# Expert stage of a perceiver block: slot tiles handled in pairs, with the combine transposes, mixes and loads placed anew

**Profiler page.** The page is one execution under the profiler, slowest core; times in us unless marked ns, Lnnn a source line. Parts: engine busy times, 40 slices in busy tenths (PEclk is TensorE's granted clock), DMA queues, the critical chain, the costliest instruction groups (busy, mean ns, idle before and its releaser), DMA issues. The chain is left out here.

```text
span 551.2 us, 9406 instructions
## 1 busy us (share of the span) xinstructions
PE 531.2 (96%) x3280; PEld 414.9 (75%) x3280; DVE 361.7 (66%) x736; ACT 363.7 (66%) x1016; POOL 361.6 (66%) x282
## 2 busy tenths in 40 slices
PE   8989899999999999999989898999999999899998
PEld 8767788888888888877756665555655887688897
DVE  2795344556454445454778898698999998698330
ACT  3435856746665775883688887359999895766320
POOL 2765989568685794863758876146465899788500
DMA  8563373774744634247329800400000733978110
GB/s 294 173 229 125 119 278 110 225 274 169 268 159 168 230 116 153 77 114 171 60 86 190 222 1 1 140 15 1 1 1 1 134 96 106 346 238 262 45 49 29
DMA packets 38669, 75.45 MB, mean 137 GB/s; under 512 B 3408, under 2 KB 27360, under 8 KB 37728
## 3 DMA queue, kind: packets, MB, share of 16 engines
q1 hardware_dynamic: 36864, 68.57, 40.6%
q10 hardware_dynamic: 1760, 6.30, 3.2%
HBM read 68.56 MB, written 6.30 MB: 136 GB/s over the span
## 5 line engine op out<-in xcount | busy, mean ns | idle before, releaser
L392 POOL TENSOR_TENSOR ctxT_lo<-front,ctxT_hi 128x1024 fp32r<-128x1024 f32 x32 | 76.7, 2405 | 46.1 <-ACT ctxT_hi L705 46.0
L505 PE MATMUL ps<-ctx_both,pT_hi 128*128 128x512 f32 x256 | 94.0, 408 | 0.0
L397 POOL TENSOR_TENSOR ctx_both<-ctx_in,ctx_both 128x1024 fp32r<-128x1024 f32 x32 | 76.5, 2395 | 14.6 <-ACT ctx_both L710 14.6
L509 PE MATMUL ps<-ctx_both,pT_lo 128*128 128x256 f32 x256 | 71.2, 280 | 0.0
L1823 PE MATMUL ps<-front,turned 128*128 128x512 f32 x128 | 59.7, 593 | 0.3 <-PEq L1035 0.3
L877 DVE TENSOR_SCALAR_CACHE_REDUCE first<-ps,qbk 128x512 f32<-128x512 f32 x32 | 24.0, 750 | 54.2 <-PE ps L487 54.1
L729 ACT CAST pT_hi<-ps 128x512 fp32r<-128x512 f32 x64 | 34.2, 590 | 35.9 <-PE ps L498 35.8
L505 PEld LDWEIGHTS ps<-ctx_both,pT_hi 128*128 128x128 f32 x256 | 48.1, 188 | 10.3
L885 DVE TENSOR_TENSOR pT_lo<-ps,pT_hi 128x512 fp32r<-128x512 f32 x64 | 41.2, 685 | 20.9 <-ACT pT_hi L729 20.8
L482 PE MATMUL ps<-ctxT_hi,qk_hi 128*128 128x512 f32 x128 | 51.6, 403 | 0.6 <-POOL ctxT_lo L392 0.5
L1968 ACT ACTIVATE comb<-comb,cneg 128x64 f32<-128x64 f32 x128 | 51.0, 420 | 0.0
(11 more groups left out here) (263 smaller groups left out, 1438.0 us busy)
## 6 DMA issues: line engine op xcount, KB each, us to landing
front<-in_ctx_turned_dram SPq DMA_DIRECT2D x32, 512.0 KB, 4.6
ctx_in<-in_ctx_dram SPq DMA_DIRECT2D x32, 512.0 KB, 3.5
back<-in_L_ffn_expert_w_dram SPq DMA_DIRECT2D x11, 1024.0 KB, 5.5
turned<-in_L_ffn_expert_w_dram SPq DMA_DIRECT2D x5, 1024.0 KB, 7.0
phi_piece<-in_phi_turned_dram ACTq DMA_DIRECT2D x8, 512.0 KB, 7.2
phi_less_dram<-phi_piece ACTq DMA_DIRECT2D x4, 512.0 KB, 3.5
front<-phi_less_dram SPq DMA_DIRECT2D x1, 2048.0 KB, 14.5
front<-in_L_ffn_expert_b_dram SPq DMA_DIRECT2D x4, 512.0 KB, 9.5
```

Of the source, the lines that this page charges most:

```text
L392: nc.gpsimd.tensor_tensor(ctxT_lo[:, n % RING, :, :], turned_in[:, n % SLOTS, :, :], ctxT_hi[:, n % RING, :, :].bitcast(F32), ALU.subtract ...
L397: nc.gpsimd.tensor_tensor(ctx_both[:, m % RING, :, 1, :], by_tile(m), ctx_both[:, m % RING, :, 0, :].bitcast(F32), ALU.subtract).then_inc( ...
L505: nc.tensor.matmul(pO[q][:], pT_hi[:, c % 2, q, j * P:(j + 1) * P], ctx_both[:, m % RING, j, :, :].rearrange("p k d -> p (k d)"), start=c ...
L509: return nc.tensor.matmul(pO[q][:, 0:D], pT_lo[:, c % 2, q, j * P:(j + 1) * P], ctx_both[:, m % RING, j, 0, :], start=False, stop=c == NCH ...
```

**Starting point.**

| what | before |
|---|---|
| time, median of 3 runs | 551.5 us (551.38 to 552.09) |
| span of the profiled execution | 551.2 us |
| TensorE (PE) busy over the span | 531.2 us, 96% |
| PE busy, 458 to 470 us | 12.00 of 12 us |
| PE busy, 470 to 480 us | 8.96 of 10 us |
| PE busy, 480 to 490 us | 9.60 of 10 us |
| PE busy, 490 to 510 us | 20.00 of 20 us |
| PE busy, 510 to 530 us | 19.24 of 20 us |
| GpSimd busy, 490 to 500 us | 9.70 of 10 us |
| granted TensorE clock, 440 to 551 us | 1.00 |
| one mixing matmul to the next, in a run of them | 0.12 us |
| four combine transposes (one block) | about 0.5 us |
| slot inputs of one slot tile (16 matmul records) | about 3.7 us |

**Computes.**

```python
logits = (einsum('tzd,ed->tze', x, phi_w) + phi_b).reshape(t, z, n, p)   # n = 64 experts, p = 32 slots
D = softmax(logits, axis=3)
C = softmax(logits, axis=2)
X = clip(einsum('tznp,tzd->npd', D, x), -33000.0, 65000.0)
X = tanh(layernorm(X))
Y = einsum('npd,ndH->npH', X, expert_w) + expert_b[:, None, :]
out = x_before + einsum('tznp,npH->tzH', C, Y)
```

**Patch.** The loop goes over 8 pairs of slot tiles. The four transposes of a pair fill one whole PSUM bank, one copy of 512 columns takes them out, the 16 expert matmuls of the pair (32 in the records) go into one bank, and bias, high part and low part are one instruction each for the pair. The two buffers of tanh outputs now hold one pair, and the copied inputs are held for two pairs. The three weight buffers stay; a load now waits for the whole pair that read its buffer. The 24 combine blocks are spread over pairs 2, 3, 6 and 7 (TURNED), and mixing starts at pairs 3 and 4 (Y_FROM). The slot inputs of the last slot tile move from the second step of the loop to pair 2.

```diff
...
             pass
         xc = sb("xc", [P, 2 * KEPT_PAIRS, D])
         xh = sb("xh", [P, 2, D])
-        xhT = sb("xhT", [P, 2, DH, P])
+        xhT = sb("xhT", [P, 2, 2, DH, P])
         power = sb("power3", [P, QT])
         rest_rows = sb("rest_rows", [P, 1])
         sstats = sb("sstats", [P, 2, 6])
...
         psL, psT, psE, psC = bank[0:4], bank[4], bank[6:8], (bank[0], bank[1], bank[5])
         psY = [bank[2 + t // 2][:, t % 2 * HID:(t % 2 + 1) * HID] for t in range(TT // 2)] + [
             bank[t][:, 0:HID] for t in range(TT // 2, TT)]
-        Y_FROM = (6, 7, 8, 9)
+        Y_FROM = (3, 3, 4, 4)
+        TURNED = {2: ((0, 3), (3, 6)), 3: ((6, 8), (8, 16)), 6: ((16, 18), (18, 20)), 7: ((20, 22), (22, 24))}
         def psX(s):
...
             return xc[:, s, :] if s < 2 * KEPT_PAIRS else disp[0][:, (s - 2 * KEPT_PAIRS) * D:(s - 2 * KEPT_PAIRS + 1) * D]
-        def turned_at(s):
-
-            if 4 <= s < 8:
-                return s - 4, 0, LB
-            return (s // 2 - 2, s % 2 * 2, s % 2 * 2 + 2) if 12 <= s else None
+        def turned_at(p):
+
+            return TURNED.get(p, ((0, 0), (0, 0)))
         def turn_bank(c, k):
             return psC[(LB * c + k) % 3 if c < TT - 2 else k % 2]
-        def mixed_until(t, s):
-
-            return max(0, min(4 * (s - Y_FROM[t] + 1), s - 2))
+        def mixed_until(t, p):
+
+            return max(0, min(8 * (p - Y_FROM[t] + 1), 2 * p - 2))
         block = st.enter_context(nc.Block())
...
                              expert_b.rearrange("(k n) h -> n k h", n=EPT)[j:j + 1].broadcast_to([NS, ST, HID])).then_inc(eb_in, 16)
             load(WS - 1)
             for k in range(WS, ST):
-                sp.wait_ge(e_mm, k - WS + 1)
+                sp.wait_ge(e_mm, (k - WS) // 2 + 1)
                 load(k)
             rows = out.rearrange("b (q p) d -> (b q) p d", p=P)
             for t in range(TT):
...
             input_scale(6)
             input_scale(7)
-            def outputs_low(s):
-                pool.wait_ge(yhi_a, s + 1)
-                nc.gpsimd.tensor_tensor(y_lo[:, s, :], mixed[:, s, :], y_hi[:, s, :].bitcast(F32), ALU.subtract).then_inc(ylo_g, 1)
-
-            for s in range(2, ST + 2):
-                outputs_low(s - 2)
-                if 4 <= s < 8:
-                    subtract_combine(SLOTWISE + s // 2, s % 2 * 2, s % 2 * 2 + 2)
-                if 8 <= s < ST:
-                    divide_all(s // 2, s % 2 * 2, s % 2 * 2 + 2)
+            def outputs_low(p):
+                pool.wait_ge(yhi_a, p + 1)
+                nc.gpsimd.tensor_tensor(y_lo[:, 2 * p:2 * p + 2, :], mixed[:, 2 * p:2 * p + 2, :], y_hi[:, 2 * p:2 * p + 2, :].bitcast(F32),
+                                        ALU.subtract).then_inc(ylo_g, 1)
+
+            for p in range(2, PAIRS + 2):
+                outputs_low(p - 2)
+                if p < 4:
+                    subtract_combine(SLOTWISE + p)
+                elif p < PAIRS:
+                    divide_all(p)
         @block.tensor
         def _(pe):
...
                                                    comb[:, c, (4 * k + j) * P:(4 * k + j + 1) * P], ident[:])
                     last.then_inc(cT_mm, 1)
-            def transpose_inputs(s):
-                pe.wait_ge(tanh_a, s + 1)
-                at_least(pe, xT_a, s)
-                for c in range(DH):
-                    last = nc.tensor.transpose(psT[:, c * P:(c + 1) * P], xh[:, s % 2, c * P:(c + 1) * P], ident[:])
+            def transpose_inputs(p):
+                pe.wait_ge(tanh_a, 2 * p + 2)
+                at_least(pe, xT_a, p)
+                for i in range(2):
+                    for c in range(DH):
+                        last = nc.tensor.transpose(psT[:, (DH * i + c) * P:(DH * i + c + 1) * P], xh[:, i, c * P:(c + 1) * P], ident[:])
                 last.then_inc(xT_mm, 1)
-            def experts(s):
-                pe.wait_ge(xT_a, s + 1)
-                pe.wait_ge(w_in[s % WS], 16 * (s // WS + 1))
-                at_least(pe, mixed_v, s - 1)
-                for n in range(EPT):
-                    rows = slice(n * NS, (n + 1) * NS)
-                    for c in range(DH):
-                        last = nc.tensor.matmul(psE[s % 2][rows, 0:HID], xhT[:, s % 2, c, rows], w_exp[s % WS][:, n, c, :],
-                                                start=c == 0, stop=c == 1)
+            def experts(p):
+                pe.wait_ge(xT_a, p + 1)
+                at_least(pe, mixed_v, p - 1)
+                for i in range(2):
+                    s = 2 * p + i
+                    pe.wait_ge(w_in[s % WS], 16 * (s // WS + 1))
+                    for n in range(EPT):
+                        rows = slice(n * NS, (n + 1) * NS)
+                        for c in range(DH):
+                            last = nc.tensor.matmul(psE[p % 2][rows, i * HID:(i + 1) * HID], xhT[:, p % 2, i, c, rows],
+                                                    w_exp[s % WS][:, n, c, :], start=c == 0, stop=c == 1)
                 last.then_inc(e_mm, 1)
+
+            def transpose_blocks(first, end):
+                for block_of in range(first, end):
+                    transpose_combine(block_of // LB, block_of % LB, block_of % LB + 1)
             def mix(t, first, end):
                 for s in range(first, end):
-                    pe.wait_ge(ylo_g, s + 1)
+                    pe.wait_ge(ylo_g, s // 2 + 1)
                     cols = slice(s * P, (s + 1) * P)
                     nc.tensor.matmul(psY[t], comb_hi[t][:, cols], y_hi[:, s, :], start=s == 0 and (t >= TT // 2 or t % 2 == 0),
                                      stop=False, skip_group_check=True)
...
             evicted(pe, NU - 1)
             slot_inputs(EARLY + 4, 0, TT)
             slot_inputs(EARLY + 5, 0, TT)
-            for s in range(ST):
-                if s == 0:
+            for p in range(PAIRS):
+                if p == 0:
                     pe.wait_ge(clip_v, 2)
-                transpose_inputs(s)
-                turn = turned_at(s)
-                if s == 4:
+                transpose_inputs(p)
+                early, late = turned_at(p)
+                if p == 2:
                     pe.wait_ge(clip_v, EARLY + 4)
-                if turn is not None:
-                    transpose_combine(turn[0], turn[1], turn[1] + 2)
-                if 1 <= s <= 2:
-                    pe.wait_ge(clip_v, 2 * s + 4)
-                if s:
-                    experts(s - 1)
-                if s < 2:
-                    slot_inputs(EARLY + 6 + s, 0, TT)
+                transpose_blocks(*early)
+                if p == 1:
+                    pe.wait_ge(clip_v, 6)
+                if p == 2:
+                    pe.wait_ge(clip_v, 8)
+                if p:
+                    experts(p - 1)
+                if p == 0:
+                    slot_inputs(EARLY + 6, 0, TT)
+                if p == 2:
+                    slot_inputs(EARLY + 7, 0, TT)
+                step = max(1, -(-(late[1] - late[0]) // 3)) if p == 3 else late[1] - late[0]
+                turned = late[0]
                 for t in range(TT // 2):
-                    first, end = mixed_until(t, s - 1), mixed_until(t, s)
+                    if p == 3 or t == 1 or p == 2:
+                        transpose_blocks(turned, min(turned + step, late[1]))
+                        turned = min(turned + step, late[1])
+                    first, end = mixed_until(t, p - 1), mixed_until(t, p)
                     if first == 0 and end > 0:
                         pe.wait_ge(clip_v, 14 if t < 2 else ST)
                         pe.wait_ge(cTlo_v, LB * (t + 1))
                     if end > first:
                         mix(t, first, end)
-                    if t == 0 and turn is not None and turn[2] > turn[1] + 2:
-                        transpose_combine(turn[0], turn[1] + 2, turn[2])
-            experts(ST - 1)
+            experts(PAIRS - 1)
             for t in range(TT // 2):
                 if t < 2:
                     transpose_combine(TT - 2, t, t + 1)
-                mix(t, mixed_until(t, ST - 1), ST - 1)
+                mix(t, mixed_until(t, PAIRS - 1), ST - 2)
             for t in range(TT // 2):
-                last = mix(t, ST - 1, ST)
+                last = mix(t, ST - 2, ST)
                 if t % 2:
                     last.then_inc(y_mm, 2)
                     transpose_combine(TT - 2, t // 2 + 2, t // 2 + 3)
...
                     act.wait_ge(cT_mm, LB * c + k + 1)
                     nc.scalar.copy(comb_hi[c][:, k * 512:(k + 1) * 512], turn_bank(c, k)[:]).then_inc(cT_a, 1)
-            def outputs_high(s):
-                act.wait_ge(mixed_v, s + 1)
-                nc.scalar.copy(y_hi[:, s, :], mixed[:, s, :]).then_inc(yhi_a, 1)
+            def outputs_high(p):
+                act.wait_ge(mixed_v, p + 1)
+                nc.scalar.copy(y_hi[:, 2 * p:2 * p + 2, :], mixed[:, 2 * p:2 * p + 2, :]).then_inc(yhi_a, 1)
+
+            def combine_blocks(first, end):
```

(81 more changed lines are left out.)

**Predicted.** TensorE was taken to set the end, busy 531.2 of 551.2 us at a granted clock of 1.00. Waits of 5.3 us against 3.7 us gained made it 1.6 us slower: 553.1 us, range 550.6 to 555.2.

**After the run.** Slower: a run takes 2.0% more time than it did.

The changed kernel takes 563.12 us (562.76 to 563.42) against 551.44 us before: 1.0203 times as long, 95% interval 1.0188 to 1.0217, so 11.7 us slower. Its profiled execution has a span of 561.4 us against 551.2, and a mean granted TensorE clock of 0.991 against 1.000.

A forecast was written before the change was run, and what follows sets the result against it.

The forecast's parts named there:

- three early waits: TensorE at the loop's start: 2.4 us for weights, about 0.9 us for tanh, about 1 us for block pacing in pair 3.
- low parts and loads: Low parts of pair 2 and weight loads of slot tiles 11 and 15 together add about 1 us of waits.
- the gain: Over eight pairs, TensorE saves about 3.5 to 4 us at most; 3.7 us in the sum.
- old waits: TensorE's idle time in the expert loop before the change, about 2.2 us, would mostly go.
- the weights of slot tile 3: Load waits for the whole first pair and lands 5.5 us later; TensorE stands about 2.4 us.
- tanh ahead of pair 3: ScalarE's late slot inputs, high part and 1.70 us tanh pair, beside 1.5 us of blocks: about 0.9 us of waiting.
- the pacing of combine blocks: In pair 3, TensorE waits on combine blocks for about 1 us.
- the hand-overs that it named: VectorE, ScalarE and GpSimd save fixed costs on merged instructions, but off the path except where TensorE waits on them.
- The clock: TensorE's granted clock taken as 1.00; no term for a fall in the sum.
- cheaper transposes and fewer switches: A pair's four transposes cost 0.55 us for 0.62; switches to mixing, 0.22 against 0.12 us, are met half as often.
- The other side: Loads alone land in about 3.5 us, pair 3 finds blocks ready: 1.5 us of waits, 549.5 us; over 0.2% faster 0.23.

**Why the prediction was wrong.**

The forecast was 553.1 us, 1.6 us slower, and the time was 563.1, 11.7 us slower. The direction held; the size failed by a factor of seven. The direction held by luck: with the three early waits that the prediction named, as they came (3.9 us), and the 1 us that it gave to low parts and loads, against the gain as it came out (3.4 us of work and the 2.2 us of old waits), the sum would be 0.7 us faster, an estimate from the traces. What made the kernel slower, longer waits for low parts and the fall of the clock, it did not see.

**The main cause.** The change moved the last slot inputs behind the expert matmuls of pair 1, their statistics on VectorE behind three low parts of combine blocks, and put four subtractions of GpSimd (5.0 us) in one piece between the first and the second low part. GpSimd's list is run in order, so it stood 12.7 us for the scale of those inputs, and TensorE stood 4.11 us for the second low part after 3.9 us of earlier waits. Undoing it in steps, with the pairs kept: slot inputs earlier alone 558.6 us, statistics earlier alone 556.6, both 555.0, subtractions split as well 552.0. So, in this order, 8.2 of the 11.7 us are the two places and 3.0 the undivided subtractions; the 555.0 has an interval of about 1.3 us to either side, so this split is rough, and the sum, 11.2, is firm. With all three placed otherwise, the pairs are level with the kernel before (1.0009, interval 0.9996 to 1.0021).

**Waits in the first four steps: two of three terms right.** The prediction said 2.4 us for the weights of slot tile 3, since its load waits for the whole first pair: 2.27 measured. It said 0.9 us for tanh ahead of pair 3: 1.00. It said about 1 us for the pacing of combine blocks: 0.63.

**Low parts: the step that failed.** The prediction put the low parts of pair 2 and the loads of slot tiles 11 and 15 at about 1 us together. The loads cost nothing, the low parts 7.0 us: 4.11 us ahead of the mixing of slot tiles 2 and 3, and four waits of 0.68 to 0.76. It took GpSimd, VectorE and ScalarE as off the path apart from the hand-overs that it named, and did not follow GpSimd's list: statistics, scale, low part, subtractions, low part. The profile before had a sign: from 490 to 500 us GpSimd was busy for 9.70 of 10 us, so a late start could hardly be made up. The four repeated waits are a hand-over of twice the size: copy 0.6 us, high part 0.6, low part 1.3, beside 2.0 us of expert matmuls. With the high part ahead of the copy, in the kernel with all three placed otherwise, the last three (2.15 us) were gone, but only 1.1 us was gained, as 0.8 us of new waits for weights came.

**The clock: not in the sum at all.** The prediction took the granted clock as 1.00. With each long stand of TensorE it fell to its lower level, 1.2 GHz (clock 0.50 at 468 to 470, 478 to 480 and 488 to 490 us, when the engine worked again), and the last slot inputs took 4.8 us instead of 3.7. With the three long waits filled by transposes that do nothing, the clock stayed at 1.00 and the time fell from 563.1 to 560.3 us. So 2.9 us of the loss are the clock's alone, with the placement as it was; they are not a further term beside the 8.2 and 3.0 us, as an edit that removes a stand removes its fall too. Summed over the windows, the lower clock took at most about 5 us of TensorE's time (for each 2 us window, 2 us times one less the clock; it stood in part of them); the rest did not come back, as TensorE then stood longer for GpSimd. The Trainium skill says in TensorE: Matmul & The Clock Gate, section "What's actually happening", that the throttled state is the default and activity releases it. The traces agree: 0.50 behind the stands, 1.00 with them filled.

**The gain: rather more than forecast.** The prediction put about 1.5 us for cheaper transposes and fewer switches, and 2.2 for old waits gone. From the loop's start to the end, the kernel before spends 95.7 us, 93.5 without its 2.2 us of listed waits. The kernel with all three placed otherwise spends 95.3 us, 90.1 without its 5.2. So the new list took some 3.4 us of work and switches off TensorE, by these two traces, and its own waits took it back. For the change: 9.1 us more waits (11.3 less 2.2), about 5 for the clock, 3.4 less work give 10.7, of 11.3 us in the traces.

**The other side.** The prediction gave 549.5 us if loads landed in about 3.5 us and blocks were ready (its terms, 1.5 us of waits against 3.7 gained, give 549.3). The loads landed in 5.7 us, so its condition did not hold, and of the changed kernel's 11.3 us of waits only 2.27 were for a load; the best kernel of these, with four edits, took 550.9 us.

**What to carry to other kernels.**

When work is merged in pairs, follow each helper engine's list in order from the first tile on: a small piece that waits (here the scale of two tiles, 0.7 us) holds all behind it, and a bulk piece of 5 us must not stand between two results that the main engine needs in turn. Split the bulk even where the results are merged: with two subtractions ahead of the second result instead of four, 3.0 us were gained. The Trainium skill says in Perfetto Trace Analysis, section "Optimizing Scalar/DVE Operations", of ScalarE and VectorE that if they are not saturated but cause bubbles on others, breaking up instructions may help. No run here breaks up an instruction; what the 3.0 us show is the like of it on GpSimd, a group of instructions split in its order. Work that fills a gap on the main engine, such as slot inputs beside a weight load, can return more than the wait that it fills, since the gap can also cost the clock: 3.3 us of waits (2.27 and 1.00) were filled by the slot inputs moved earlier, and 4.6 us gained.

**What was not expected of the hardware.**

The granted clock did not fall during a stand of 2.27 us but behind it: it read 1.00 until TensorE resumed at 466.5 us, 0.72 over 466 to 468 and 0.50 over 468 to 470, so the price was paid by matmuls behind the gap and not in it. In a stand of 4.62 us, with the slot inputs moved earlier, it fell inside the stand and was at 0.50 when TensorE resumed. Behind a stand of 1.91 us it fell too (0.53); with the subtractions split, stands of 1.35 and 1.69 us left it at 1.00. What decides between these, no run here shows.

The clock also fell, in some executions, in code that no edit touches: 0.97 and 0.94 at 40 to 60 and 60 to 80 us in one profiled execution, whose loop then began some 3 us later than in five others (457.5 against 454.3 to 454.9 us). A gain of 1 to 3 us is therefore read from medians and from the loop alone, not from one span.

Two edits that each remove part of the same waits do not add up: 4.6 and 6.6 us alone, 8.2 together. With the statistics early alone the wait for the second low part was gone; with the slot inputs early as well TensorE came to it sooner and stood 1.91 us.
